# Anew laid turns at both ends of a four-lane graph kernel, and ten products of a tile of ones ahead of TensorE's first turn

## What was changed

The strings of turns of all five queues are laid out anew at their start and at their end; the long middle part is as it was. At the end all four lanes now take turns until the last few. At the start the load of W1 goes ahead of the first graph's, lanes 1 and 2 get their first turns sooner, and the set-up pieces stand elsewhere. TensorE multiplies the tile of ones by itself ten times (into lane 3's first bank) ahead of its first turn; GpSimd's fill of that tile moves to the front, with a semaphore. One wait of VectorE now takes the later of `agga` and `agg`, which is still `agg`.

```diff
+FIRST_PRODUCTS = 10
-TURNS_SP = """a0 x0 a1 x1 w w w w a2 x2 w w w w a3 x3 w w w w w w w a0 x0 o0 a1 x1 o1 a2 x2 o2 a3 x3 o3 a0 x0 o0 a1 x1 o1
+TURNS_SP = """w a0 a2 a1 x0 w x1 w w w w w w x2 a3 x3 w w w w w w w a0 x0 o0 a1 x1 o1 a2 x2 o2 a3 x3 o3 a0 x0 o0 a1 x1 o1
...
-TURNS_PE = """00000000w0 0101001111 0011000010 1021201102 0022121022 1010011001 2123231020 2103101332 3201330212
+TURNS_PE = """001102w000 1001321101 0102302012 2110202101 0320302010 1301012030 1212310130 0010012121 3230210301
...
-    1303221010 0110012123 2310202103 1013323201 3302121122 1123233213 1321212331 2132322332 2333223232
-    3232333333 33333"""
...
+    3333203321 0123231310 0313212021 2130323231 2120131323 2302123131 1311320020 0223212313 3033102021
+    2033213103 02233"""
...
-TURNS_SC = """00000w0000 1111w01w10 0011w001w0 2222001202 110120211w 0201333311 0203103202 0012313221 3120000022
+TURNS_SC = """w001200101 12w0123323 3100wwww02 1110230012 0220031010 0101121030 1313020212 0102123010 1020221210
...
-TURNS_DV = """000000w0w0 000101wwww 0w01111000 1011011122 0112222111 0120000221 0220323w10 0000020w2w w033332202
+TURNS_DV = """00w1122000 0w0111133w w00www1001 0102222011 112000w023 23331ww022 w112123101 3023000021 2022303330
...
-TURNS_GP = """00000111w0 10w00w01w2 2210120110 1w23332012 3122100230 0031230233 2113011102 3013003220 1222130120
+TURNS_GP = """0001122120 1w23333w00 ww0w100110 1221001202 1132301230 1220300020 3113011102 3013003220 1222130120
...
+            pe.wait_ge(ones_set, 1)
+            for _ in range(FIRST_PRODUCTS):
+                nc.tensor.matmul(ps[3][:, 0, 0:P], ones[:, :], ones[:, :], start=True, stop=True)
...
-                dve.wait_ge(*after("agg", q, it))
+                dve.wait_ge(*after_both("agga", "agg", q, it))
...
         def _(pool):
+            nc.gpsimd.memset(ones[:, :], 1.0).then_inc(ones_set, 1)
             nc.gpsimd.memset(ident[:, :], 0.0).then_inc(const_set, 1)
...
-            nc.gpsimd.memset(ones[:, :], 1.0)
```

More of the change, by code:

```diff
@@ L16 @@
 TINY = 1e-30
+FIRST_PRODUCTS = 10
 LEAST = 1.2e-38
 ONCE_SP = """dW1, dgam, db1, dW2, dC1, da, dbet, dc3, db2, dC2, dc2, dC3, dWT, dc1, dw"""
-TURNS_SP = """a0 x0 a1 x1 w w w w a2 x2 w w w w a3 x3 w w w w w w w a0 x0 o0 a1 x1 o1 a2 x2 o2 a3 x3 o3 a0 x0 o0 a1 x1 o1
+TURNS_SP = """w a0 a2 a1 x0 w x1 w w w w w w x2 a3 x3 w w w w w w w a0 x0 o0 a1 x1 o1 a2 x2 o2 a3 x3 o3 a0 x0 o0 a1 x1 o1
     a2 x2 o2 a3 x3 o3 a0 x0 o0 a1 x1 o1 a2 x2 o2 a3 x3 o3 a0 x0 o0 a1 x1 o1 a2 x2 o2 a3 x3 o3 a0 x0 o0 a1 x1 o1
-    a2 x2 o2 a3 x3 o3 a0 x0 o0 a1 x1 o1 a2 x2 o2 a3 x3 o3 a0 x0 o0 a1 x1 o1 a2 x2 o2 a3 x3 o3 o0 o1 o2 o3"""
+    a2 x2 o2 a3 x3 o3 a0 x0 o0 a1 x1 o1 a2 x2 o2 a3 x3 o3 a0 x0 o0 a1 x1 o1 a2 x2 o2 a3 x3 o3 o1 o0 o2 o3"""
 STEPS_PE = """Ka, K, Z, U1a, U0, U1, hT0, hT1, Pa, Pm, Pb, ya, y, Z1a, Z1, X1a, X1, S2a, S2, X2a, X2, S3a, S3, o3a, o3,
@@ L51 @@
     3132032131 3301202110 2013333311 0203103202 0012313221 3120000022 1310210313 1123200332 2031111133
[2 rows of a table removed]
-    0203103202 0012313221 3120221312 1313112323 3223133223 2222333323 333333"""
[2 rows of a table added]
+    0212332121 3233012023 2133131122 0032123103 3021201312 3102023023 313023"""
 STEPS_DV = """HT, Be, dmax, drec, Dn, Kl, Zl, Upre0, Upre1, bnh, hTl0, aggrh, hTl1, V, t1, bn1, aggr1, nb1, Z1l, S2l, S3l,
@@ L71 @@
     3201323323 1102232221 1322120333 3331313222 2113103120 3003022313 3033220332 3100000020 2033332202
[3 rows of a table removed]
-    3333333333 3"""
[3 rows of a table added]
+    0220333233 3"""
 STEPS_GP = """aTl, Bel, w_col, xl, rsh, xb, Vl, rs1, x1l, X1l, X2l, x1b, rs2, rs3, Al, rs4"""
 ONCE_GP = """C1l, WTl, C2l, C3l, wl"""
-TURNS_GP = """00000111w0 10w00w01w2 2210120110 1w23332012 3122100230 0031230233 2113011102 3013003220 1222130120
+TURNS_GP = """0001122120 1w23333w00 ww0w100110 1221001202 1132301230 1220300020 3113011102 3013003220 1222130120
     1103312333 2012312210 0230003123 0233211301 1102301300 3220122213 0120110331 2333201231 2210023000
@@ L81 @@
     2012221301 2011033123 3320123122 1002300031 2302332113 0111023013 0032201222 1301201103 3123332012
[1 row of a table removed]
-    1102301300 3220122213 0120110331 2333201231 2210023312 3233211323 3322333"""
[1 row of a table added]
+    3111100120 3222022311 0333330122 1123300231 2332110322 1332310231 0213023"""
 def names(steps):
@@ L178, in graph_layers @@
         const_set = sem("const_set")
+        ones_set = sem("ones_set")
         loaded = {name: sem(f"{name}_in") for name in ("W1", "b1", "W2", "gam", "bet", "b2", "C1", "c1", "C2", "c2", "C3",
@@ L195, in after, with after_both @@
                     return sems[q], done(steps, step, it)
+        def after_both(one, other, q, it):
+            return max(after(one, q, it), after(other, q, it), key=lambda wait: wait[1])
         def st(q, which):
```

## What the kernel has to compute

```python
def hypergraph_conv(x, adj, W, b):      # layer 0, twice
    H = (adj != 0); w = adj[:, 0, :]    # weights: first row
    m = Be * (H^T @ (x @ W^T))          # Be = 1/count
    return Dn * (H @ m) + b             # Dn = 1/(H @ w)
x = ln(x + L0(x, adj))   # relu(conv 256->512), ln, conv 512->256, + x
x = ln(x + L1(x, adj))   # three GCN layers: adj @ (x @ W) + b, relu after two
x = ln(x + L2(x, adj))   # relu(concat[x, (adj @ x)/deg] @ W^T)
x = ln(x + L3(x, adj))   # y = x @ w; s = y @ a; A = s_i + s_j
#   A = exp(leaky(tanh(A/8)*8)) * adj, rows rescaled; out = A @ x @ w
```

## Where the time went without the edit

| quantity | value |
|---|---|
| device time, median of 3 runs | 961.45 us (958.62 to 963.09) |
| profiled execution, its own time | 959.66 us |
| its span | 957.9 us |
| PE busy | 904.5 us (94%) |
| DVE busy | 712.7 us (74%) |
| ACT busy | 657.0 us (69%) |
| POOL busy | 497.8 us (52%) |
| chain that ended last, by engine | PE 81%, ACT 7%, POOL 5%, DVE 3% |

### Its profile

The page is one execution under the profiler, slowest core; times in us unless marked ns, Lnnn a source line. Parts: engine busy times, 40 slices in busy tenths (PEclk is TensorE's granted clock), DMA queues, the critical chain, the costliest instruction groups (busy, mean ns, idle before and its releaser), DMA issues.

```text
span 957.9 us, 18601 instructions
## 1 busy us (share of the span) xinstructions
PE 904.5 (94%) x6992; PEld 869.9 (91%) x6992; DVE 712.7 (74%) x2065; ACT 657.0 (69%) x1255; POOL 497.8 (52%) x596
## 2 busy tenths in 40 slices
PE   5799999999999999999999999999999999999763
PEld 4689999999999999999999999999999999999662
DVE  4557877887787778777877877787778777777642
ACT  4457777777777777677777767777777767776532
POOL 2656555445565655556555545565645556554311
PEclk9999999999999999999999999999999999999975
DMA  8000011110010111001011101001111001010000
GB/s 233 4 1 13 23 34 35 34 33 25 24 31 27 34 35 34 24 24 33 23 34 35 34 26 33 23 24 33 34 34 35 23 25 33 23 34 12 13 11 11
DMA packets 30057, 29.90 MB, mean 31 GB/s; under 512 B 2320, under 2 KB 29584, under 8 KB 29968
## 3 DMA queue, kind: packets, MB, share of 16 engines
q1 hardware_dynamic: 29968, 28.72, 10.1%
HBM read 20.32 MB, written 8.39 MB: 30 GB/s over the span
## 4 chain that ended last, share of the span: by engine, by line
PE 81%; ACT 7%; POOL 5%; DVE 3%; issue 2%; DMA 0%; POOLq 0%; ACTq 0%; DVEq 0%
PE ps L314 74%; POOL op_low L933 5%; PE ps L457 3%; ACT hid L591 3%; PE ps L412 3%; ACT op_high L550 2%; PE ps L498 1%; ACT cur L529 1%; DVE stats L774 0%; ACT op_high L581 0%; POOL small L1004 0%; DMA adj<-in_adjT_dram 0%; ACT hid L600 0%; DVE small L791 0%; DVE tmp L867 0%
## 5 line engine op out<-in xcount | busy, mean ns | idle before, releaser
L1004 POOL TENSOR_TENSOR small<-small,minus_half 128x2 f32<-128x2 f32 x160 | 111.8, 699 | 240.9 <-DVE small L783 240.8
L748 DVE TENSOR_TENSOR op_low<-ps,op_high 128x512 fp32r<-128x512 f32 x192 | 130.9, 682 | 91.5 <-ACT op_high L581 91.5
L581 ACT ACTIVATE op_high<-ps 128x512 fp32r<-128x512 f32 x192 | 114.1, 594 | 118.2 <-PE ps L314 98.4
L933 POOL TENSOR_TENSOR op_low<-hid,op_high 128x512 fp32r<-128x512 f32 x96 | 124.2, 1294 | 53.6 <-ACT op_high L550 53.6
L933 POOL TENSOR_TENSOR rows_low<-cur,rows_high 128x512 fp32r<-128x512 f32 x64 | 76.6, 1197 | 91.3 <-ACT rows_high L544 91.1
L529 ACT ACTIVATE cur<-tmp,small 128x256 f32<-128x256 f32 x192 | 104.5, 592 | 20.4 <-DVE small L791 17.8
L774 DVE BATCH_NORM_STATS2 stats<-tmp 128x6 f32<-128x256 f32 x256 | 96.1, 418 | 3.2
L591 ACT ACTIVATE hid<-ps,c_t 128x256 f32<-128x256 f32 x128 | 53.3, 467 | 48.7 <-PE ps L314 48.7
L550 ACT ACTIVATE op_high<-hid 128x512 fp32r<-128x512 f32 x96 | 60.7, 632 | 10.3 <-DVE hid L810 8.2
L933 POOL TENSOR_TENSOR aT_low<-adj,aT_high 128x512 fp32r<-128x512 f32 x32 | 41.4, 1295 | 37.1 <-ACT aT_high L536 37.0
L314 PE MATMUL ps<-W2T_high,big_high 128*128 128x256 f32 x256 | 52.2, 286 | 4.4 <-DVE W2T_low L682 4.4
(11 more groups left out here) (165 smaller groups left out, 2943.4 us busy)
## 6 DMA issues: line engine op xcount, KB each, us to landing
adj<-in_adjT_dram SPq DMA_DIRECT2D x32, 256.0 KB, 2.6
cur<-in_x_dram SPq DMA_DIRECT2D x32, 256.0 KB, 2.7
out_dram<-hid SPq DMA_DIRECT2D x32, 256.0 KB, 2.1
tmp<-in_C_dram SPq DMA_DIRECT2D x3, 256.0 KB, 8.8
raw_W<-in_W1T_dram SPq DMA_DIRECT2D x1, 512.0 KB, 5.7
raw_W<-in_W2T_dram SPq DMA_DIRECT2D x1, 512.0 KB, 8.0
raw_WT<-in_WT_dram SPq DMA_DIRECT2D x1, 512.0 KB, 7.6
b_t<-in_b_dram SPq DMA_DIRECT2D x1, 256.0 KB, 6.4
```

What stands on the lines that cost most here:

```text
L581: nc.scalar.activation(op[q][0][:, :, :], bank[q][0], ACT.Copy).then_inc(sc_done[q], 1)
L748: nc.vector.tensor_tensor(op[q][1][:, :, :], bank[q][0], f32(op[q][0][:, :, :]), ALU.subtract).then_inc(dv_done[q], 1)
L933: return nc.gpsimd.tensor_tensor(dst, whole, f32(high), ALU.subtract)
L1004: nc.gpsimd.tensor_tensor(col(q, RS), mv(q)[:, :, 1], minus_half[:, :], ALU.pow)\
```

## A guess before measuring

TensorE was taken to bound the kernel only in its middle, with gains at the ends: 961.5 - 18 (end) - 5 (start) = 938.5 us, range 927 to 951 us.

## Measured

The kernel now needs 3.2% less time.

The kernel takes 931.06 us after the change (929.50 to 931.57) against 961.59 us before it: a ratio of 0.968 with an interval of 0.966 to 0.971, so 30.5 us less, where 23 us less were forecast. The time lies inside the forecast range of 927 to 951 us, near its lower end.

What follows compares the result with a forecast made beforehand.

Steps and rivals of the forecast that it cites:

- TensorE bounds only the middle, and the ends can be won: Whole kernel: TensorE is busy 756.68 of 760 us from 100 to 860 us; gains lie before and after.
- At the old end 31 us are idle and 11 us are lost to the slow rate: From 860 us on: TensorE idle about 31 us; 23 busy us between 910 and 950 us are about 12 us of work.
- A little under half of the 42 us come back: 18 us: End: full overlap could return 31 + 11 = 42 us; the last lane's normalise and store stay, so 18 us.
- The start brings 5 us: First 60 us, TensorE idle for 19 us: faster rate and fewer holes, less W1's load delay, net 5 us.
- W1's load ahead of the first graph's costs up to 3 us: Start: 512 KB at 173 GB/s loaded first delay the first turn by up to 3 us.
- The ten products fit into the first empty stretch and give a faster rate: Start: products of ones fit before 6.12 us; with earlier lanes 1 and 2 they give faster rate and fewer holes.
- The strongest way to the other side: Last 100 us: VectorE steps queue, taking back 18 us and some 5 more; first turn late too: 967 us, slower 0.05.

## Review

### Why the prediction was right in its direction and short in its size

The main cause of the gain is the new order at the end. With it alone the kernel took 940.57 us in place of 962.36, 21.8 us of the 30.9 that all new turns bring. By the traces, with the same products, TensorE's idle time in the last stage falls by 13.7 us and its busy time by 7.4 us. While four lanes take turns until near the end, the hops of one lane between ScalarE, VectorE and GpSimd are covered by products of the others (TensorE's waits in that stage fall from 23.0 to 9.6 us), and the clock stays at its upper level until 920 us. The forecast was 938.5 us and the kernel takes 931.1: both ends bring more than they were forecast to.

- *TensorE bounds only the middle, and the ends can be won.* Right: the middle takes 607.5 us before and 607.3 us after.
- *At the old end 31 us are idle and 11 us are lost to the slow rate.* The idle time is as read (30.9 us). The clock is a real cost of its own: products of ones put in the old end's gaps, with no real work moved, held it at 1.00 from 900 to 940 us and took 5.5 us off the kernel before. That is half of the 11 us of the forecast, for two reasons. The 11 us took all 23 us in which TensorE is busy from 910 to 950 us as slow, while the stages' granted clock of 0.66 to 0.76 there (0.50 is the lower level throughout) says that only a part was: the real products of the last stage took 7.3 us less, and not 11. And of these 7.3 us, 4.9 came off the length of the stage; the rest is more time without real products, which was seen as longer waits at single steps but not followed one by one.
- *A little under half of the 42 us come back: 18 us.* Mis-sized: it was 21 to 22 us, 13.7 us of them from the idle time (30.9 to 17.2 us). The share of a half had no row behind it; that it came out near is in part luck.
- *The start brings 5 us.* Mis-sized, and for a reason that failed: the new start alone measured 9.7 us. The step was that the ten products help and that W1's load ahead of the first graph's costs up to 3 us. The first does not hold: without the products the time was 931.44 us against 931.06 with them. The second was priced too high: TensorE did begin 2.9 us later (9.04 in place of 6.12 us), but with the first graph's adjacency loaded ahead of W1 again, it began 2 us sooner and a store of the middle came only 0.9 us sooner; the ratio to before was 0.966 against 0.968 for the change as it is, with intervals that overlap. What the start wins are the holes behind it. Before, TensorE waited 4.4 us for the low part of the centred W2 and 3.3 us in three waits for ScalarE, among others:

```profile
PE ps L314 <- DVE W2T_low L682: 4.4, 1, 4.4
PE ps L314 <- ACT op_high L550: 3.3, 3, 1.7
```

  After, lanes 1 and 2 have work there, and from 12.1 to 38 us it waits for nothing. Up to the same store TensorE was without real work for 19.8 us before. After, it is idle for 8.8 us and busy with the ones for 4.6, so without real work for 13.5 us; with the products taken away it is 14.0 us. So fewer holes account for about 6 of the 6.9 us by which that store comes earlier.
- *The ten products fit into the first empty stretch and give a faster rate.* They fit, and give nothing that the times show. They end at 5.6 us, and 3.4 idle us follow. In the trace of the new start with the old end, the granted clock is down while the first real products run (they begin at 9.27 us, and the products of ones ended at 5.6 us):

```profile
5.00:10.00 5.00, 1.36 (x7) 1.09 (x7) 4.35 (x16) 4.66 (x10) 3.54 (x5) 0.94 1.08 315
10.00:15.00 5.00, 3.92 (x18) 3.63 (x18) 3.66 (x13) 3.94 (x9) 5.00 (x11) 0.50 1.03 318
15.00:20.00 5.00, 5.00 (x28) 4.66 (x28) 4.09 (x14) 2.12 (x4) 2.73 (x3) 0.88 0.99 290
```

  Eighteen products brought the first real ones to the fast rate (four in 0.71 us in place of 1.20) and gave 932.3 us, no less: the engine then waited longer for ScalarE, and was back at the slow rate when lane 1's products began at 12.19 us. From about there TensorE no longer waits, and there its rate does count. In the five traces with the new start the first products at a faster rate begin at 14.91, 15.37, 15.48, 15.98 and 16.68 us, and the store that is the first landmark follows at 149.92, 150.78, 150.21, 151.28 and 151.66 us: on the whole, the later the rise, the later the store.
- *The strongest way to the other side, that four lanes' VectorE steps queue up in the last 100 us.* It did not come. VectorE is busy for 9.17 of 10 us from 910 to 920 us, so the seed of it is there, but TensorE's waits for ScalarE and VectorE together in the last stage are 9.6 us against 23.0 us before.

What stays open: which of the five strings at the start does the most, and the 2.5 us between the 7.2 us that the profiled executions show for the start and the 9.7 us of the timed runs. The profiled execution of the kernel before was one of its quicker ones (959.66 us, with medians of 961.6 to 964.1 us), and that of the new start with the old end was the slowest of its four (953.61 us). The clock's rise at the start, which differs from one execution to the next (below), is large enough for the difference: with the old start the store that is the first landmark came at 158.58, 158.69 and 160.95 us in three traces. But that it is the cause was not shown.

### What to carry to other kernels

When one engine bounds a kernel that plays several independent lanes, lay out the last rounds so that the lanes end together: a staggered end leaves the last lane alone in its chain, and pays twice, in idle time (13.7 us here) and in the clock that falls under it (7.4 us of busy time here, of which some 5 us reached the total when the clock alone was held up). Compare two traces from landmarks in the unchanged part, such as the stores here; that divides the gain before any experiment is made. Products made to raise TensorE's clock took 5.5 us off here in the gaps of the old end, where the real products followed within about 1 us, and nothing that the times show ahead of the first turn, where idle time and a wait for ScalarE came before TensorE set the pace.

### What the runs showed of the hardware

- The moment at which TensorE's rate rises at the start is not fixed by the turns and the times of the products. The old turns of the start were run in three kernels. The same product with W1, in the kernel before:

```profile
13.77 0.70 PE L314 MATMUL ps<-W1T_high,op_high 128*128 128x512 f32 x2 [0.78 <-ACT op_high L581]
```

  in the kernel before with its old end's gaps filled:

```profile
13.94 0.70 PE L317 MATMUL ps<-W1T_high,op_high 128*128 128x512 f32 x2 [0.78 <-ACT op_high L590]
```

  and in the kernel with only the end's turns new:

```profile
13.96 1.19 PE L318 MATMUL ps<-W1T_high,op_high 128*128 128x512 f32 x2 [0.78 <-ACT op_high L589]
...
17.51 1.91 PE L318 MATMUL ps<-W1T_high,op_low 128*128 128x512 f32 x4
20.42 1.06 PE L416 MATMUL ps<-ident,hid 128*128 128x128 f32 x8 [1.01 <-DVE hid L768]
```

  It is fast in the first two and still slow until after 19 us in the third, though up to there the products of the last two start within 0.02 us of each other, and the same store came at 158.58, 158.69 and 160.95 us. The Trainium skill, TensorE: Matmul & The Clock Gate, Part 1, says too that the number of slow products changes between runs of one kernel. It puts the spread of the transition at 500 ns to either side, for sustained activity. Here, with idle gaps between the products, it is over 5 us between two executions, and for a start like this one the measurement decides.
- The granted clock of 1.00 that the stages up to 20 us show in the kernel after is not what the products ran at: two of 256 columns take 0.63 us each time from 14.12 to 16.7 us, and 0.40 us later.

```profile
10.00:15.00 5.00, 3.99 (x19) 3.64 (x18) 3.57 (x11) 3.70 (x9) 5.00 (x11) 1.00 1.01 295
```

  Early in a span the products' own durations are the better witness.
- VectorE and GpSimd slow each other down. The subtraction that gives W1's low part reads two tensors from SBUF. VectorE, after:

```profile
6.29 2.29 DVE L663 TENSOR_TENSOR W1T_low<-raw_W,W1T_high 128x1024 fp32r<-128x1024 f32 x1
```

  With the adjacency loaded first GpSimd had nothing to do while it ran:

```profile
6.23 1.22 DVE L663 TENSOR_TENSOR W1T_low<-raw_W,W1T_high 128x1024 fp32r<-128x1024 f32 x1 [1.47 <-ACT W1T_high L526]
```

  On GpSimd, after, a piece of 2 columns beside that subtraction takes 1.18 us, and 0.19 us later on:

```profile
7.45 1.18 POOL L943 TENSOR_TENSOR inv_count_low<-small,inv_count_high 128x2 fp32r<-128x2 f32 x1
...
10.13 0.19 POOL L943 TENSOR_TENSOR inv_count_low<-small,inv_count_high 128x2 fp32r<-128x2 f32 x1
```

  The Trainium skill, GPSIMD Engine Reference, Key points, says that the two engines share their interfaces to SBUF and contend when VectorE reads two SBUF inputs; the trace agrees, with 2.29 us against 1.22 us. It is so in all eight traces: the subtraction takes 2.27 to 2.30 us in the four where GpSimd starts a piece of 512 columns just before it, and 1.22 us in the four where GpSimd has nothing to do. That piece of GpSimd takes its usual 1.27 us (6.22 to 7.49 us in the kernel after), and the 1.18 us of the small piece end with VectorE's subtraction at 8.6 us. This looks as if the two engines took turns; that is a reading of the times, not shown by a run.
